# GRU gates of a graph network: summed in PSUM instead of on VectorE

## What was changed

W4 a is accumulated on the bank that holds U3 h, the r tanh reads that bank, then (W3 - W4) a is accumulated on the same bank and the z tanh reads it. W3 - W4 is formed once, at the start. The copy to hu and both additions are gone, the orders of the engines are otherwise as they were. The z product now waits for the r tanh, and the W5 product for the low part of a instead of the r addition.

```diff
-        def three(pe, dst, lhs, rhs, start, stop):
+        def three(pe, dst, lhs, rhs, start, stop, shared=False):
...
             def r_tanh_part(g, n):
-                act.wait_ge(r_sum, step(g, n) + 1)
-                act.activation(rt[:, k_, :, :], rt[:, k_, :, :], ACT.Tanh, ...)
+                act.wait_ge(r_mm, step(g, n) + 1)
+                act.activation(rt[:, k_, :, :], feat(GQ)[:, k_, :, :], ACT.Tanh, ...)
...
             def z_tanh_part(g, n):
-                act.wait_ge(z_sum, step(g, n) + 1)
-                act.activation(zt[:, k_, :, :], zt[:, k_, :, :], ACT.Tanh, ...)
+                act.wait_ge(z_mm, step(g, n) + 1)
+                act.activation(zt[:, k_, :, :], feat(GQ)[:, k_, :, :], ACT.Tanh, ...)
...
-            def hu_copy(g, n):
-                act.wait_ge(hu_mm, step(g, n) + 1)
-                act.activation(hu[:, k_, :, :], feat(GQ)[:, k_, :, :], ACT.Copy).then_inc(hu_copied, 1)
...
-            def r_sum_part(g, n):
-                dve.wait_ge(r_mm, step(g, n) + 1)
-                dve.wait_ge(hu_copied, step(g, n) + 1)
-                dve.tensor_tensor(rt[:, k_, :, :], feat(GP)[:, k_, :, :], hu[:, k_, :, :], ALU.add).then_inc(r_sum, 1)
...
-            def z_sum_part(g, n):
-                dve.wait_ge(z_mm, step(g, n) + 1)
-                dve.tensor_tensor(zt[:, k_, :, :], feat(GQ)[:, k_, :, :], hu[:, k_, :, :], ALU.add).then_inc(z_sum, 1)
...
             def hu_part(g, n):
-                features(GQ, o, U3, hhi, hlo).then_inc(hu_mm, 1)
+                features(GQ, o, U3, hhi, hlo, stop=False).then_inc(hu_mm, 1)
             def r(g, n):
-                features(GP, o, W4, ahi, alo).then_inc(r_mm, 1)
+                features(GQ, o, W4, ahi, alo, start=False).then_inc(r_mm, 1)
             def z(g, n):
-                pe.wait_ge(hu_copied, step(g, n) + 1)
-                pe.wait_ge(a_lo, step(g, n - o) + KB)
-                features(GQ, o, W3, ahi, alo).then_inc(z_mm, 1)
+                pe.wait_ge(r_tanh, step(g, n) + 1)
+                features(GQ, o, W34, ahi, alo, start=False, shared=True).then_inc(z_mm, 1)
             def v5(g, n):
-                pe.wait_ge(r_sum, step(g, n) + 1)
+                pe.wait_ge(a_lo, step(g, n - n % KB) + KB)
             def hn_turn(g, n):
                 pe.wait_ge(h_new, step(g, n) + 1)
-                pe.wait_ge(z_sum, step(g, n) + 1)
```

More of the change, by code:

```diff
@@ L51 @@
 SCALAR_ORDER = """
-    c_yhi.0+3 c_yhi.1+3 m_vcopy.1+2 m_qhi.0+2 m_qhi.1+2 g_hucopy.1+1 g_norm+0 m_exp.0+2 g_rtanh.0+1
+    c_yhi.0+3 c_yhi.1+3 m_vcopy.1+2 m_qhi.0+2 m_qhi.1+2 g_norm+0 m_exp.0+2 g_rtanh.0+1
     c_norm0.0+3 m_exp.1+2 g_rtanh.1+1 c_norm0.1+3 g_rhi.0+1 g_rhi.1+1 g_ztanh.0+1 c_x1hi.0+3 c_x1hi.1+3
@@ L55 @@
     c_hcopy.1+3 g_hncopy.0+1 m_ohi.0+2 g_hhi.1+1 m_exp.3+2 g_hncopy.1+1 g_ahi.2+1 c_hcopy.2+3 c_hcopy.3+3
-    m_exp.4+2 g_ahi.3+1 g_hucopy.2+1 m_ptcopy.2+2 m_exp.5+2 m_ptcopy.3+2 g_hucopy.3+1 c_exp+3 g_rtanh.2+1
+    m_exp.4+2 g_ahi.3+1 m_ptcopy.2+2 m_exp.5+2 m_ptcopy.3+2 c_exp+3 g_rtanh.2+1
     m_ohi.1+2 g_rtanh.3+1 g_rhi.2+1 g_rhi.3+1 c_etcopy+3 m_exp.6+2 m_exp.7+2 c_eluexp.0+3 g_ztanh.2+1
@@ L59 @@
     m_ptcopy.7+2 g_hncopy.2+1 m_ohi.3+2 g_ahi.4+1 g_hhi.3+1 g_hncopy.3+1 c_eluexp.1+3 c_norm1.0+3
-    g_ahi.5+1 m_norm0.0+2 g_hucopy.4+1 g_hucopy.5+1 g_rtanh.4+1 m_norm0.1+2 g_rtanh.5+1 g_rhi.4+1
+    g_ahi.5+1 m_norm0.0+2 g_rtanh.4+1 m_norm0.1+2 g_rtanh.5+1 g_rhi.4+1
     c_norm1.1+3 g_rhi.5+1 g_ztanh.4+1 g_vtanh.4+1 g_vtanh.5+1 g_ztanh.5+1 m_ht+2 m_h0hi+2 m_x2hi.0+3
-    m_x2hi.1+3 g_ahi.0+2 m_khi.0+3 m_khi.1+3 g_ahi.1+2 g_hucopy.0+2 m_vcopy.0+3
+    m_x2hi.1+3 g_ahi.0+2 m_khi.0+3 m_khi.1+3 g_ahi.1+2 m_vcopy.0+3
@@ L63 @@
 """
 VECTOR_ORDER = """
-    c_ylo.0+3 c_ylo.1+3 g_stats+0 m_qlo.0+2 m_qlo.1+2 c_x1sum.0+3 c_stats.0+3 m_max.0+2 g_rsum.0+1
-    c_x1sum.1+3 c_stats.1+3 m_max.1+2 g_rsum.1+1 g_zsum.0+1 g_rh.0+1 m_max.2+2 g_rh.1+1 m_prd.0+2
-    m_prd.1+2 g_rlo.0+1 g_rlo.1+1 m_max.3+2 c_x1lo.0+3 g_zsum.1+1 c_x1lo.1+3 g_update.0+1 g_update.1+1
+    c_ylo.0+3 c_ylo.1+3 g_stats+0 m_qlo.0+2 m_qlo.1+2 c_x1sum.0+3 c_stats.0+3 m_max.0+2     c_x1sum.1+3 c_stats.1+3 m_max.1+2 g_rh.0+1 m_max.2+2 g_rh.1+1 m_prd.0+2
+    m_prd.1+2 g_rlo.0+1 g_rlo.1+1 m_max.3+2 c_x1lo.0+3 c_x1lo.1+3 g_update.0+1 g_update.1+1
@@ L68 @@
     m_olo.0+2 g_hlo.0+1 m_prd.2+2 g_hlo.1+1 m_max.4+2 m_max.5+2 g_alo.2+1 m_prd.3+2 g_alo.3+1 c_scores+3
[L69 to L72, removed]
@@ L73 @@
-    g_rsum.5+1 g_rh.4+1 m_stats.2+2 g_rh.5+1 g_rlo.4+1 m_x3sum.1+2 g_rlo.5+1 m_stats.3+2 g_zsum.4+1
-    g_zsum.5+1 m_norm1.0+2 m_norm1.1+2 g_update.4+1 g_update.5+1 m_x2lo.0+3 m_x2lo.1+3 m_h0lo+2 g_res+1
+    m_prd.4+2 m_prd.5+2 c_erd+3 m_olo.1+2 g_rh.2+1 g_rh.3+1 m_max.6+2 g_rlo.2+1
+    m_max.7+2 g_rlo.3+1 c_eluin.0+3 m_prd.6+2 m_prd.7+2 c_eluout.0+3 g_update.2+1     m_olo.2+2 g_hlo.2+1 c_stats.2+3 g_update.3+1 m_olo.3+2 c_eluin.1+3 g_alo.4+1 m_obias.0+2 g_hlo.3+1
+    m_stats.0+2 m_obias.1+2 c_eluout.1+3 g_alo.5+1 m_stats.1+2 c_stats.3+3 m_x3sum.0+2
@@ L75 @@
+    g_rh.4+1 m_stats.2+2 g_rh.5+1 g_rlo.4+1 m_x3sum.1+2 g_rlo.5+1 m_stats.3+2     m_norm1.0+2 m_norm1.1+2 g_update.4+1 g_update.5+1 m_x2lo.0+3 m_x2lo.1+3 m_h0lo+2 g_res+1
     m_klo.0+3 m_klo.1+3 g_alo.0+2 g_alo.1+2
@@ L103, in gnn_stack @@
         W0, WQ, WK, WV, WP = (pair(n, [128, KB, D]) for n in ("w0", "wq", "wk", "wv", "wp"))
-        W3, W4, W5, U3, U5 = (pair(n, [128, KB, D]) for n in ("w3", "w4", "w5", "u3", "u5"))
+        W34, W4, W5, U3, U5 = (pair(n, [128, KB, D]) for n in ("w34", "w4", "w5", "u3", "u5"))
         W1 = pair("w1", [128, KB, D + 2])
@@ L220, in gnn_stack @@
         a_mm, a_hi, a_lo = sem("a_mm"), sem("a_hi"), sem("a_lo")
-        hu_mm, hu_copied = sem("hu_mm"), sem("hu_copied")
-        r_mm, r_sum, r_tanh, rh_done, rh_hi, rh_lo = (sem(n) for n in ("r_mm", "r_sum", "r_tanh", "rh_done", "rh_hi", "rh_lo"))
-        z_mm, z_sum, z_tanh = sem("z_mm"), sem("z_sum"), sem("z_tanh")
+        hu_mm = sem("hu_mm")
+        r_mm, r_tanh, rh_done, rh_hi, rh_lo = (sem(n) for n in ("r_mm", "r_tanh", "rh_done", "rh_hi", "rh_lo"))
+        z_mm, z_tanh = sem("z_mm"), sem("z_tanh")
         hv_mm, hv_tanh, hv_diff, hv_scaled, h_new = (sem(n) for n in ("hv_mm", "hv_tanh", "hv_diff", "hv_scaled", "h_new"))
@@ L254, in inner @@
             return KB * (T - 1) * g + n
-        def three(pe, dst, lhs, rhs, start, stop):
-            pe.matmul(dst, lhs[0], rhs[1], start=start, stop=False)
-            pe.matmul(dst, lhs[1], rhs[0], start=False, stop=False)
-            return pe.matmul(dst, lhs[0], rhs[0], start=False, stop=stop)
+        def three(pe, dst, lhs, rhs, start, stop, shared=False):
+            pe.matmul(dst, lhs[0], rhs[1], start=start, stop=False, skip_group_check=shared)
+            pe.matmul(dst, lhs[1], rhs[0], start=False, stop=False, skip_group_check=shared)
+            return pe.matmul(dst, lhs[0], rhs[0], start=False, stop=stop, skip_group_check=shared)
         def run(order, parts, iterate, prepare={}):
@@ L304, in gnn_stack @@
         WEIGHTS = ((W0, raw_w0), (W1, raw_w1), (WK, raw_k), (WV, raw_v), (WQ, raw_q), (WP, raw_p),
-                   (U3, raw_u3), (W4, raw_4[0]), (W3, raw_3[0]), (W5, raw_5[0]), (U5, raw_u5))
+                   (U3, raw_u3), (W4, raw_4[0]), (W34, raw_3[0]), (W5, raw_5[0]), (U5, raw_u5))
         ATT, GATES = slice(2, 6), slice(6, 11)
@@ L585, in a_hi_part @@
                 act.activation(ahi[:, k_, :, :], feat(GP)[:, k_, :, :], ACT.Copy).then_inc(a_hi, 1)
-            def hu_copy(g, n):
-                k_ = n % KB
-                act.wait_ge(hu_mm, step(g, n) + 1)
-                act.activation(hu[:, k_, :, :], feat(GQ)[:, k_, :, :], ACT.Copy).then_inc(hu_copied, 1)
             def r_tanh_part(g, n):
                 k_ = n % KB
-                act.wait_ge(r_sum, step(g, n) + 1)
-                act.activation(rt[:, k_, :, :], rt[:, k_, :, :], ACT.Tanh, bias=bias_r[:, k_:k_ + 1], scale=0.5).then_inc(r_tanh, 1)
+                act.wait_ge(r_mm, step(g, n) + 1)
+                act.activation(rt[:, k_, :, :], feat(GQ)[:, k_, :, :], ACT.Tanh, bias=bias_r[:, k_:k_ + 1], scale=0.5).then_inc(r_tanh, 1)
             def rh_hi_part(g, n):
@@ L603, in z_tanh_part @@
                 k_ = n % KB
-                act.wait_ge(z_sum, step(g, n) + 1)
-                act.activation(zt[:, k_, :, :], zt[:, k_, :, :], ACT.Tanh, bias=bias_z[:, k_:k_ + 1], scale=0.5).then_inc(z_tanh, 1)
+                act.wait_ge(z_mm, step(g, n) + 1)
+                act.activation(zt[:, k_, :, :], feat(GQ)[:, k_, :, :], ACT.Tanh, bias=bias_z[:, k_:k_ + 1], scale=0.5).then_inc(z_tanh, 1)
             def hv_tanh_part(g, n):
@@ L635, in gate_weights @@
             def gate_weights():
-                act.wait_ge(raw_ready, 4)
+                act.wait_ge(raw_ready, 5)
                 split(WEIGHTS[GATES])
@@ L647, in _ @@
                                "m_exp": p_exp, "m_ptcopy": pt_copy, "m_ohi": o_hi_part, "m_norm0": o_norm,
```

(14 more changed lines are left out.)

## What the kernel has to compute

```python
h = x
for _ in range(3):
    a_in = jnp.einsum('nm,bmd->bnd', in_mat, h)    # in_mat = out_mat = adj
    a_out = jnp.einsum('nm,bmd->bnd', out_mat, h)
    av = jnp.concatenate([a_in, a_out], axis=-1)
    z = sigmoid(_lin(av, w3_w, w3_b) + _lin(h, u3_w, u3_b))
    r = sigmoid(_lin(av, w4_w, w4_b) + _lin(h, u3_w, u3_b))
    hv = jnp.tanh(_lin(av, w5_w, w5_b) + _lin(r * h, u5_w, u5_b))
    h = (1.0 - z) * h + z * hv
```

## The kernel as it stood

| | before |
|---|---|
| median time | 1585.41 us |
| profiled execution, time and span | 1581.1 us, 1581.0 us |
| TensorE (PE) busy | 1438.1 us, 91% |
| VectorE (DVE) busy | 1300.8 us, 82% |
| ScalarE (ACT) busy | 1047.0 us, 66% |
| GpSimd (POOL) busy | 600.8 us, 38% |
| chain that ended last | PE 41%, DVE 32%, issue 13%, ACT 11% |
| mean granted TensorE clock | 0.975 of full speed |

### One profiled run, no edit

How to read it: one execution, slowest core, us unless ns; L and a number is a source line. 1 busy time by engine, 2 the same in 40 slices (tenths; PEclk the granted TensorE clock), 3 DMA queues, 4 the chain that set the end, 5 groups by cost and what they waited for, 6 DMA issues and landing times.

```text
span 1581.0 us, 28631 instructions
## 1 busy us (share of the span) xinstructions
PE 1438.1 (91%) x8768; PEld 1191.4 (75%) x8768; DVE 1300.8 (82%) x3824; ACT 1047.0 (66%) x2716; POOL 600.8 (38%) x843
## 2 busy tenths in 40 slices
PE   4757999999999999999999999999989999999985
PEld 3546788787777877777877787787778777877764
DVE  4555888989888898988889888898988889897765
ACT  3354858677585866758586675867668586867653
POOL 2243244535334452432435244343623434352400
PEclk8788999999999999999999999999999999999998
DMA  4101011020101102010110201001020110101000
GB/s 143 41 1 27 15 27 28 1 55 1 43 11 27 27 0 54 0 40 13 27 27 0 54 0 41 13 20 34 0 54 0 27 27 1 41 1 41 1 14 14
DMA packets 41257, 39.23 MB, mean 25 GB/s; under 512 B 3776, under 2 KB 41152, under 8 KB 41152
## 3 DMA queue, kind: packets, MB, share of 16 engines
q1 hardware_dynamic: 41152, 38.16, 9.3%
HBM read 12.98 MB, written 8.39 MB: 14 GB/s over the span
## 4 chain that ended last, share of the span: by engine, by line
PE 41%; DVE 32%; issue 13%; ACT 11%; POOL 1%; DVEq 0%; DMA 0%; ACTq 0%; SPq 0%; POOLq 0%
PE MP L258 4%; DVE r_lo L876 4%; PE MP L260 4%; PE MP L259 4%; DVE x L842 3%; PE GP L258 3%; PE GP L959 3%; ACT p L545 3%; PE GP L260 3%; PE GP L259 3%; DVE p L803 3%; PE GQ L258 3%; PE GQ L259 2%; PE GQ L260 2%; DVE rt L870 2%
## 5 line engine op out<-in xcount | busy, mean ns | idle before, releaser
L440 POOL TENSOR_TENSOR p<-p,prd 128x512 f32<-128x512 f32 x128 | 163.5, 1292 | 307.2 <-DVE prd L813 307.2
L545 ACT ACTIVATE p<-p,pnm 128x128 f32<-128x128 f32 x512 | 199.2, 395 | 33.2 <-DVE pnm L807 32.8
L258 PE MATMUL GP<-a_lo,w_hi 128*128 128x512 f32 x384 | 156.3, 407 | 0.0
L260 PE MATMUL GP<-a_hi,w_hi 128*128 128x512 f32 x384 | 151.9, 396 | 0.0
L259 PE MATMUL GP<-a_hi,w_lo 128*128 128x512 f32 x384 | 151.8, 395 | 0.0
L803 DVE CUSTOM_DVE_ANT_0 p<-MP,mask 128x128 f32<-128x128 f32 x512 | 117.8, 285 | 15.6 <-issue 15.6
L389 POOL TENSOR_TENSOR gln_ve<-gln_mv,eps 128x4 f32<-128x4 f32 x16 | 3.2, 203 | 330.9 <-DVE gln_mv L714 330.9
L545 ACT ACTIVATION_READ_ACCUMULATOR p<-p,pnm 128x1 f32 x512 | 98.5, 192 | 0.0
L605 ACT ACTIVATE zt<-zt,bias_z 128x512 f32<-128x512 f32 x96 | 68.9, 717 | 43.6 <-DVE zt L881 43.2
L258 PE MATMUL CP<-w_lo,c_hi 128*128 128x256 f32 (+1 forms) x256 | 77.9, 304 | 19.3 <-DVE c_lo L733 17.8
L860 DVE TENSOR_TENSOR rt<-GP,hu 128x512 f32<-128x512 f32 x96 | 66.3, 690 | 35.3 <-PE GP L260 33.6
(11 more groups left out here) (198 smaller groups left out, 4895.8 us busy)
## 6 DMA issues: line engine op xcount, KB each, us to landing
kd_both<-k_both SPq DMA_DIRECT2D x128, 128.0 KB, 2.6
xin<-in_x SPq DMA_DIRECT2D x16, 512.0 KB, 3.5
out<-hv SPq DMA_DIRECT2D x16, 512.0 KB, 2.9
p<-in_w SPq DMA_DIRECT2D x2, 256.0 KB, 4.6
p<-in_wqkv SPq DMA_DIRECT2D x2, 256.0 KB, 5.5
pt<-in_w SPq DMA_DIRECT2D x2, 256.0 KB, 3.3
hu<-in_w SPq DMA_DIRECT2D x2, 256.0 KB, 4.4
rt<-in_w SPq DMA_DIRECT2D x2, 256.0 KB, 4.9
```

The costliest lines, as they stand in the source:

```text
L258: pe.matmul(dst, lhs[0], rhs[1], start=start, stop=False)
L260: return pe.matmul(dst, lhs[0], rhs[0], start=False, stop=stop)
L440: pool.tensor_tensor(p, p, prd[b % 2][:, block_heads(k_)].unsqueeze(2).to_broadcast((128, HB, N)), ALU.mult).then_inc(sc_norm, 1)
L545: last = act.activation(p[:, h_, :], p[:, h_, :], ACT.Exp, bias=pnm[b % 2][:, h_:h_ + 1], scale=SCALE, accum_out=pden[b % 2][:, h_:h_ + 1])
```

## Measured

New time over old: 0.9892, so faster.

The changed kernel took 1568.89 us (median of 4 runs, 1568.2 to 1570.76) against 1587.55 us for the kernel before beside it; the ratio is 0.9892 with a 95% interval of 0.9864 to 0.992, so it is faster by 1.1%, 18.7 us.

A forecast was written before the change was run, and what follows sets the result against it. No single engine bounds the kernel's middle; the chain passes between TensorE, VectorE and ScalarE. 3.8 - 1.4 = 2.4 us per pass, 16 passes, 38 us, taken as 30 off 1585: 1555 us, range 1515 to 1597.

The forecast's parts named there:

- five removed instructions: On the chain of waits: one addition for r, three for z, one copy of U3 h, together 3.11 us per pass.
- That makes 3.8 us per pass: Saving per pass: 3.11 us of removed instructions on the chain plus 0.7 us ahead of the x3 normalisation.
- The x3 term: Ahead of VectorE's normalisation that the x3 transposes wait for: additions removed earlier there save about 0.7 us more per pass.
- The stall of z: z accumulates on the bank the r tanh reads, so TensorE idles about 1.4 us per pass there.
- a tanh reads PSUM instead of SBUF: ScalarE's tanh reading PSUM instead of SBUF should cost about the same.
- The opposing case: Removed additions only uncover TensorE as limit, stall stays: 22 us more, 1607 us; slower by over 0.5% 0.18.

## Afterwards

### Why the time came near the forecast for a wrong reason

The forecast was 1555 us, faster by 30 us, because five removed instructions stood on the chain of waits. The kernel became faster by 18.7 us, but not by those instructions; that the time came near the forecast was luck.

**The main cause.** VectorE's program runs 11 of its passes in a run-time loop, and the change moved that loop to another place in the program. Where it lay in the kernel before, its instructions were fetched again in every pass: VectorE stood still for 4.6 us at each turn, TensorE waited for c_lo, the first thing that VectorE then computed, and such a pass took 93.3 us instead of 90.2. VectorE's waits in the kernel before (us in total, times, longest; "issue" means that the profile shows nothing it waited for):

```profile
DVE c_lo L733 <- issue: 46.2, 10, 4.7
```

Taking 12 additions per pass out of the program moved the loop's beginning from instruction 832 to 797, where the stand at the turn was 2.3 us and the pass took 91.1 us. About 2.1 us in each of ten passes is 21 us; in the same two traces the passes around these ten, with the end, became 3.2 us longer, which leaves 17.8 us, near the 18.7 us measured.

That place, not work, did this is shown by one instruction: the kernel before with a single one-column memset at the head of VectorE's program, and all its additions, took 1554.59 us, 31 us less. And a kernel without the additions, filled up with one-column memsets so that the loop lay exactly where it lay before, took 1589.71 us, no faster than the kernel before (ratio 1.0025, 1.001 to 1.0039); with one wait more ahead of the loop, and nothing else changed, it took 1561.00 us (ratio 0.985). The kernel before was not run with its loop at 797.

**What the change itself is worth: nothing that was measured.** With the fetch gone from both, by one memset at the head of VectorE's program in the kernel before and 36 in the changed one, they took 1554.59 us and 1554.95 us; their ratios to the kernel before, 0.981 (0.9782 to 0.9837) and 0.9798 (0.9773 to 0.9822), overlap. Traces of these two give 90.3 and 90.1 us for a pass. With the loop written out in both, the changed kernel was 6 us slower (1560.58 against 1554.70 us); that these two pairs differ isn't explained.

**The step that failed** was the sum: "That makes 3.8 us per pass", the 3.11 us of removed instructions read off the chain and 0.7 us for their neighbours. (The same chain also held a sixth removed piece, 0.35 us of a copy of U3 h at 729.86, which the sum left out.) With the fetch gone from both, the starts of TensorE's matmuls show what the removal was worth: a pass became 0.17 us shorter, not 2.4. The gap ahead of the U5 product of the first half-step, which waits for r, closed by 0.35 us (2.61 to 2.26), and about as much was lost to the new wait of z. An instruction on the chain is worth its time only as far as nothing else stands close behind it. Here TensorE did. The windows view (span of the window; TensorE, its weight loads, VectorE, ScalarE, GpSimd; clock, DMA share, GB/s) of the kernel before and then of the changed one, both with the fetch gone:

```profile
500.00:900.00 400.00, 389.72 (x2435) 327.45 (x2434) 352.44 (x1065) 289.77 (x770) 163.38 (x226) 1.00 0.09 25
500.00:900.00 400.00, 388.06 (x2437) 328.05 (x2437) 327.45 (x1013) 274.66 (x737) 163.86 (x225) 1.00 0.10 26
```

TensorE is busy 97% of 400 us in both, all at the higher clock level, while VectorE's work falls from 352.44 to 327.45 us.

**The x3 term was wrong.** Additions gone ahead of the normalisation of x3 were to shorten TensorE's wait for it, taken as 2.35 us in each of 14 waits. That misread the row: of its 32.9 us one wait alone was 16.4 us, which leaves 1.3 us for each of the others. The wait stayed at 33.0 us, for VectorE now waits there for GpSimd's layer-norm factors, 16.2 us in 16 waits; with the fetch gone from both kernels it even grew, from 33.1 to 36.5 us.

**The stall of z was right in kind and too large.** Forecast was that TensorE idles 1.4 us per pass because the z product now waits for the r tanh. The gap that holds it grew by 0.87 us in the changed kernel, and by 0.31 us where both kernels ran without the fetch, so part of it went with the fetch; by which waits wasn't followed. That a tanh reads PSUM instead of SBUF cost nothing, as forecast: the r tanh took 674 ns on average, 714 ns before.

**What was overlooked.** The opposing case named in the forecast was that the removed additions only uncover a TensorE that is already the limit, with a stall of 22 us on top. Its first half is what the change itself did; the stall did not come to more than the 0 to 6 us above, and the accident of place turned the sign. The trace of the kernel before had the place to read: the row of 46.2 us above, TensorE waiting 17.8 us for that c_lo, and passes of 93.3 us in the loop beside 90.2 us outside.

### What to carry to other kernels

Compare the passes inside a run-time loop with those written out: the same work at another length points to the loop's turn, not to the work. Any edit of an engine's program moves its loop, so before a small gain or loss is put down to an edit, shift the loop by a few idle instructions, or write it out, in both kernels. And a saving read off the chain is an upper bound until the engine that runs next is known to be idle there.

### What the runs showed of the hardware

One instruction more ahead of VectorE's loop (833 instead of 832) ended five instruction transfers per pass and cut VectorE's stand at the turn of the loop from 4.6 us to 1.4 us; what is left is a wait for ScalarE, which passes without a turn have too.

At the turn of the kernel before that ends at 790.35 us, one transfer of 8 KB started at 785.47 us and the next at 788.63 us, with 512 KB of data transfers, which spread K over the attention heads, between them. The stand follows the second one: in all ten turns c_lo started 1.41 to 1.50 us after its end. With those data transfers moved away the second came 2.4 to 2.7 us behind the first instead of 2.8 to 3.2 us, and c_lo followed its end by 1.24 to 1.42 us. In the changed kernel, with the loop at 797, the two started only 0.5 to 0.7 us apart, and c_lo followed by 1.78 to 1.84 us. That the stand is a wait for these transfers is not recorded by the profile; it is concluded from these times, and from the stand coming and going with the transfers in every kernel with a loop.

The Trainium skill, "Runtime: NRT & Kernel Launch", section "Instruction fetch mechanics", says that a taken branch whose target isn't in the current window of two pages makes the engine wait for a fetch of that page. The stand of 4.6 us with the transfers, and of 1.4 us without, agrees with it. The page gives pages of 16 KiB; on the small queue the packets were of 8 KB (0.65 MB in 79).

Why the border lies between 832 and 833, why loops of 296 to 320 instructions are kept on one side of it and not on the other, and why the second transfer comes so much sooner at 797 than at 832 stays open. TensorE and ScalarE turned their loops without such a stand in these traces, and GpSimd stood 0.2 to 0.4 us.
